# Lots of weights staged four deep, and split at the front of steps six to eight

### Which function is being tuned?

```python
# L0: x + tanh(g) * attention
k = einsum('bdm,mk->bdk', conv1(source, to_k_w, to_k_b), proj_k)     # and v
scores = einsum('bdhn,bdhk->bhnk', qh, kh) / DH ** 0.5
prob = softmax(scores, axis=-1)
msg = conv1(einsum('bhnk,bdhk->bdhn', prob, vh).reshape(b, D, N), merge_w, merge_b)
h = conv1(concatenate([x, msg], axis=1), mlp_w1, mlp_b1)             # batch norm, relu
return conv1(h, mlp_w2, mlp_b2)
# L0 ffn, L1: weights used by every tile of the second phase
x = x + tanh(g_ffn[0]) * einsum('bsd,ed->bse', layernorm(x), identity)
gate_out, up_out = quant_gemm(qg, sg, w_gate), quant_gemm(qu, su, w_up)
out = quant_gemm(qi, si, w_down)
```

### What was edited?

There are four stages instead of two. Lot i uses stage i % 4: the two stages of before, and two in a tile that is free at that time (the space that measured lots used before, for the first eight; the upper half of the first half of IT; then the keys' tile KE). A lot i from the fifth on waits for the split of lot i - 4. A table gives the beat at which each fetch is issued, up to four lots ahead. The splits stand at beats 1 to 8 of step 6 (gate and down), 13 and 14 of step 6 and 1 and 2 of step 7 (up), and 1 to 8 of step 8 (identity).

```diff
--- before.py
+++ after.py
@@ -129,7 +129,11 @@
         MORE = WU[:, 1].rearrange("p t i -> p (t i)").bitcast(F32).rearrange("p (a n) -> p a n", a=2)
         MEASURED = [MORE[:, i, :] for i in range(2)]
 
-        STAGES = [PROJ[:].rearrange("p t k -> p (t k)"), QKW[:]]
+
+        lines = lambda v: [v[:, 0:N], v[:, N:2 * N]]
+        OTHERS = [MEASURED[::-1], lines(IT[:, 0, 4:8, :].rearrange("p t n -> p (t n)").bitcast(F32)),
+                  lines(KE[:].rearrange("p a h e k -> p (a h e k)").bitcast(F32))]
+        stage = lambda i: (PROJ[:].rearrange("p t k -> p (t k)"), QKW[:], *OTHERS[0 if i < 8 else 1 if i < 12 else 2])[i % 4]
 
 
         halves = lambda t: t.rearrange("p c n -> p (c n)").bitcast(F16).rearrange("p (c n t) -> p c n t", n=N, t=2)[:, :, :, 1]
@@ -183,7 +187,7 @@
         sums_in = sem("sums_in"); inverse = sem("inverse"); inv_out = sem("inv_out"); inv_in = sem("inv_in"); msg_scaled = sem("msg_scaled")
         mu_out = [sem(f"mu_out{i}") for i in range(2)]; msg_in = sem("msg_in")
         xr_ready = sem("xr_ready"); x1_out = sem("x1_out")
-        lot_in = [sem(f"lot_in{i}") for i in range(2)]; again_in = [sem(f"again_in{i}") for i in range(2)]
+        lot_in = [sem(f"lot_in{i}") for i in range(2)]; again_in = [sem(f"again_in{i}") for i in range(4)]
         lot_max = sem("lot_max"); max_out = sem("max_out"); max_in = sem("max_in")
         w_scale = sem("w_scale"); w_high = sem("w_high"); w_low = sem("w_low")
         zeros = sem("zeros"); consts = sem("consts"); gates = sem("gates"); w_set = sem("w_set"); bn1 = sem("bn1"); bn2 = sem("bn2")
@@ -253,7 +257,11 @@
         measured_in = lambda s: range(MEASURE * (s - 1), min(MEASURE * s, LOTS)) if 1 <= s < SCALE_STEP else range(0)
 
         IT_LOTS, WG_LOTS, WU_LOTS, WD_LOTS = range(0, 8), range(8, 12), range(12, 16), range(16, 20)
-        SPLITS = ((BATCH - 2, 4, (*WG_LOTS, *WD_LOTS)), (BATCH - 1, 4, (*WU_LOTS,)), (BATCH, 7, (*IT_LOTS,)))
+        SPLITS = ((BATCH - 2, 1, (*WG_LOTS, *WD_LOTS)), (BATCH - 2, 13, (*WU_LOTS[0:2],)), (BATCH - 1, 1, (*WU_LOTS[2:4],)), (BATCH, 1, (*IT_LOTS,)))
+
+        FETCHES = {(BATCH - 3, 9): (0, 1), (BATCH - 2, 0): (2, 3), (BATCH - 2, 3): (4,), (BATCH - 2, 4): (5,), (BATCH - 2, 5): (6,), (BATCH - 2, 6): (7,),
+                   (BATCH - 2, 8): (8,), (BATCH - 2, 9): (9,), (BATCH - 1, 0): (10, 11), (BATCH - 1, 1): (12, 13), (BATCH, 0): (14, 15),
+                   (BATCH, 3): (16,), (BATCH, 4): (17,), (BATCH, 5): (18,), (BATCH, 6): (19,)}
         split_order = [n for _, _, of_step in SPLITS for n in of_step]
 
         def split_at(s, k):
@@ -765,10 +773,11 @@
                     for j in range(2):
                         act.wait_ge(ps_full[j], BEATS * BATCH)
                     act.wait_ge(xw_low, CH * (BATCH - 1))
+                    act.wait_ge(w_low, i)
                 if i == 0:
                     act.wait_ge(w_scale, 5)
-                act.wait_ge(again_in[i % 2], 16 * (i // 2 + 1))
-                nc.scalar.activation(lots[n][2][0], lot_view(STAGES[i % 2], n), ACT.Identity, scale=UP[:, w:w + 1]).then_inc(w_high, 1)
+                act.wait_ge(again_in[i % 4], 16 * (i // 4 + 1))
+                nc.scalar.activation(lots[n][2][0], lot_view(stage(i), n), ACT.Identity, scale=UP[:, w:w + 1]).then_inc(w_high, 1)
 
             def layers(s, k):
                 if k in (6, 10):
@@ -1130,13 +1139,14 @@
                 w, i = lots[n][0], split_order.index(n)
                 if n == WD_LOTS[0]:
                     dve.wait_ge(q_out, 32 * CH * BATCH)
+                    dve.wait_ge(xw_low, CH * (BATCH - 2))
                 elif n == WU_LOTS[0]:
                     dve.wait_ge(w_scale, 5)
                 elif n == IT_LOTS[0]:
                     for j in range(2):
                         dve.wait_ge(ps_full[j], BEATS * BATCH)
                 dve.wait_ge(w_high, i + 1)
-                nc.vector.scalar_tensor_tensor(lots[n][2][1], lot_view(STAGES[i % 2], n), UP[:, w:w + 1], lots[n][2][0],
+                nc.vector.scalar_tensor_tensor(lots[n][2][1], lot_view(stage(i), n), UP[:, w:w + 1], lots[n][2][0],
                                                ALU.mult, ALU.subtract).then_inc(w_low, 1)
 
             def lot_maximum(n):
@@ -1265,15 +1275,19 @@
                     pool.dma_start(lot_view(MEASURED[n % 2], n), lots[n][1]).then_inc(lot_in[n % 2], 16)
 
             def fetch_again(i):
-                if i < LOTS:
-                    n = split_order[i]
-                    if i == 0:
-                        for use in (("source", 0), ("k", 0), ("q", 3)):
-                            j, m = pj_place[(BATCH - 1, *use)]
-                            pool.wait_ge(pj_read[j], m + 1)
-                    elif i >= 2:
-                        pool.wait_ge(w_low, i - 1)
-                    pool.dma_start(lot_view(STAGES[i % 2], n), lots[n][1]).then_inc(again_in[i % 2], 16)
+                n = split_order[i]
+                if i == 0:
+                    for use in (("source", 0), ("k", 0), ("q", 3)):
+                        j, m = pj_place[(BATCH - 1, *use)]
+                        pool.wait_ge(pj_read[j], m + 1)
+                elif i == 2:
+                    pool.wait_ge(w_scale, 1)
+                elif i == 10 or i == 14:
+                    for j in range(2):
+                        pool.wait_ge(ps_full[j], BEATS * (BATCH if i == 14 else BATCH - 1))
+                if i >= 4:
+                    pool.wait_ge(w_low, i - 3)
+                pool.dma_start(lot_view(stage(i), n), lots[n][1]).then_inc(again_in[i % 4], 16)
 
             def share_maxima():
                 pool.wait_ge(lot_max, LOTS + WEIGHTS)
@@ -1350,12 +1364,8 @@
                     fetch(measured_in(s)[measure] + 2)
                 if s == SCALE_STEP and k == 5:
                     share_maxima()
-                before = split_at(s, k - 1) if k else split_at(s - 1, BEATS - 1)
-                if before is not None:
-                    fetch_again(split_order.index(before) + 2)
-                if s == SPLITS[0][0] and k == 1:
-                    for i in range(2):
-                        fetch_again(i)
+                for i in FETCHES.get((s, k), ()):
+                    fetch_again(i)
 
             for s in range(BATCH + 2):
                 for k in range(BEATS):
```

### What does the profiler show before the change?

One profiled execution on the slowest core, in us unless ns is written; L12 is line 12 of the kernel. 1 busy time (PEld: TensorE's weight loads), 2 busy tenths in 40 slices (PEclk: granted clock), 3 DMA queues, 4 the chain that ended last, 5 costly groups with the idle time before them and its releaser, 6 DMA issues. The chain is left out here.

```text
span 1263.9 us, 16429 instructions
## 1 busy us (share of the span) xinstructions
PE 1066.6 (84%) x5888; PEld 551.2 (44%) x5888; DVE 896.2 (71%) x1708; ACT 562.8 (45%) x814; POOL 325.1 (26%) x281
## 2 busy tenths in 40 slices
PE   3366877999999998969694856999999999999955
PEld 3144433444545453423231334555555555555532
DVE  5586579798888987675634426787778788888862
ACT  0113334555555554637451313555554444454541
POOL 3001012233233232232322202223322222233321
PEclk9687788999999998989897978999999999999988
DMA  6443435758594836555433351111121212221000
GB/s 198 127 129 124 127 102 168 223 149 265 154 277 142 258 110 141 138 155 171 139 124 87 117 177 66 51 67 68 67 85 67 68 67 70 88 77 67 34 18 33
DMA packets 77424, 151.56 MB, mean 120 GB/s; under 512 B 28768, under 2 KB 33504, under 8 KB 76320
## 3 DMA queue, kind: packets, MB, share of 16 engines
q1 hardware_dynamic: 59376, 95.71, 24.5%
q10 hardware_dynamic: 12096, 33.58, 8.2%
q0 software_dynamic: 5872, 21.24, 5.4%
HBM read 106.45 MB, written 44.04 MB: 119 GB/s over the span
## 5 line engine op out<-in xcount | busy, mean ns | idle before, releaser
L1079 DVE TENSOR_REDUCE NMAX<-pm 128x4 f32<-128x512 f32 x256 | 164.0, 683 | 86.9 <-PE pm L399 86.4
L730 ACT ACTIVATE PT<-ps,SCALE 128x512 f32<-128x512 f32 x256 | 160.9, 680 | 110.6 <-PE ps L399 108.2
L1507 PE MATMUL t_pa<-IT,t_XT 128*128 128x512 f16 x768 | 174.0, 384 | 1.5 <-DVE t_XT L1851 1.5
L399 PE MATMUL pm<-WU,IT 128*128 128x256 f16 x512 | 88.0, 290 | 43.0 <-DVE NMAX L1079 21.9
L1760 POOL TENSOR_TENSOR t_RSTD<-t_VE,t_MHALF 128x1 f32<-128x1 f32 x48 | 33.3, 693 | 330.1 <-DVE t_VE L1805 330.1
L399 PE MATMUL pw<-INV,W1MP 128*128 128x512 f16 x256 | 91.2, 398 | 31.3 <-DVE MSG L1110 31.3
L1507 PEld LDWEIGHTS t_pa<-IT,t_XT 128*128 128x128 f16 x768 | 75.8, 99 | 87.6 <-issue 3.9
L399 PE MATMUL pw<-XW,W1P 128*128 128x512 f16 x384 | 98.6, 395 | 3.7 <-DVE XR L1127 2.3
L399 PE MATMUL ps<-IT,KE 128*128 128x512 f16 x256 | 79.5, 390 | 20.2 <-ACT PT L730 8.7
L1675 ACT ACTIVATE t_XBF<-t_XB,t_NMR,t_RSTD 128x1024 bf16<-128x1024 f32 x16 | 19.9, 1241 | 170.3 <-DVE t_NMR L1809 170.3
L1330 POOL CAST HH<-H 128x512 f16<-128x512 f32 x64 | 49.7, 777 | 163.1 <-ACT H L751 163.1
(11 more groups left out here) (280 smaller groups left out, 2055.4 us busy)
## 6 DMA issues: line engine op xcount, KB each, us to landing
head_messages<-MU SPq DMA_DIRECT2D x64, 256.0 KB, 3.4
WG<-in_ctx_t ACTq DMA_DIRECT2D x8, 1024.0 KB, 5.1
WD<-in_x ACTq DMA_DIRECT2D x8, 1024.0 KB, 6.1
q_parts<-WD SPq DMA_DIRECT2D x32, 256.0 KB, 2.8
IT<-q_parts SPq DMA_DIRECT2D x64, 128.0 KB, 3.0
XR<-in_x ACTq DMA_DIRECT2D x8, 1024.0 KB, 8.3
MSG<-head_messages SPq DMA_DIRECT2D x16, 512.0 KB
x<-XR ACTq DMA_DIRECT2D x16, 512.0 KB, 3.4
```

Of the source, the lines that this page charges most:

```text
L399: return nc.tensor.matmul(dst, l, r, start=first, stop=last, **kw)
L730: nc.scalar.activation(PT[:, g % 2, 2 * j + e, :], ps[e][:], ACT.Exp, scale=SCALE[:, b % 3:b % 3 + 1]).then_inc(ps_read[e], 1)
L1079: nc.vector.tensor_reduce(NMAX[:, t:t + 2, 2 * p:2 * p + 2], pm[i][:].rearrange("p (t e k) -> p t e k", t=2, k=LAND), AX_X, ALU.max, negat ...
L1507: return nc.tensor.matmul(dst, l, r, start=first, stop=last, **kw)
```

### What were the times without the change?

| | |
|---|---|
| median of 3 runs | 1268.27 us (1266.16 to 1269.27) |
| the profiled execution | 1265.73 us, its span 1263.9 us |
| PE busy | 1066.6 us, 84% of the span |
| DVE busy | 896.2 us, 71% |
| ACT busy | 562.8 us, 45% |
| POOL busy | 325.1 us, 26% |
| PE busy, 500 to 540 us of the span | 39.7 of 40 us |
| PE busy, 540 to 580 us | 29.5 of 40 us |
| PE busy, 620 to 640 us | 12.2 of 20 us |
| PE busy, 660 to 720 us | 38.6 of 60 us |

### What was predicted before the run?

Each attention step was taken to hang on the chain through sums, inverses and scaled messages. Gains of 5 + 2.5 + 5.2 less 3 us gave 9.7 us against 1268.3: 1258.5 us, 1252 to 1264.5 in 8 of 10 cases.

### What happened to the run time?

Change in run time: +0.67%.

The changed kernel takes 1276.48 us (median of 5, 1273.0 to 1276.78) against 1269.27 us (median of 5): the ratio is 1.0067, 95% interval 1.0047 to 1.0086. It is slower by 7.2 us. The profiled execution took 1276.48 us, its span is 1274.7 us, 10.8 us more than that of before.

A forecast was written before the change was run, and what follows sets the result against it.

The forecast's parts named there:

- each step hangs on the chain of sums, inverses and scaled messages: Steps six to eight: softmax sums, inverses through memory, scaled messages, then eight rounds of TensorE, relu and split bound each step.
- The change doesn't touch that transfer: Steps six to eight: the inverses' way through memory, where VectorE idles (7.42 us in step six), is left alone.
- 1 us in all for fetches beside it: Steps six to eight: fetches now beside the inverses' transfer may land it a little later, costing 1 us in all.
- its strongest rival: Crowded fetches delay the inverses 4 to 5 us in each of three steps, ending at 1271 us; slower overall got 0.05.
- a gain of 5 us behind the scaling: Step six: the lot at 563.65 and the next no longer hold up the first two relus, saving 5 us.
- a gain of 2.5 us: Step seven: the lot at 629.23 and a split between the two scalings no longer cost about 2.5 us.
- a gain of 4.7 us as no lot stands between the relus: Step eight: relus two to eight take 15.6 us instead of 20.3, saving 4.7 us.
- 0.5 us from casts on GpSimd: Step eight: GpSimd's casts no longer run beside splits, saving about 0.5 us more.
- Splits ahead of the inversion: Steps six and seven: splits on VectorE before the sums are inverted add about 1 us in each step.
- two splits between the scalings of step eight: Step eight: two added splits between the message scalings are mostly hidden behind GpSimd's casts.
- The lower clock of TensorE at the start of each run of layers: Steps six to eight: TensorE, idle longer before each run of layers, may begin it at the lower clock; no size given.

The follow-up runs named there:

- the kernel with three extra fetches: The kernel before, plus three unread 512 KB fetches at beats 3, 4 and 5 of step 6, splits unmoved: 1270.73 us, ratio 1.0035.

### Why was the prediction wrong?

Forecast were 1258.5 us, 10 us faster; measured was 7.2 us slower (1276.48 against 1269.27 us, ratio 1.0047 to 1.0086). The main cause: the fetches, now issued earlier in each step, run beside the transfers that carry the inverted sums of the softmax through memory, on which each step of the attention phase hangs, and make them late. In step 6 the write of 64 KB took 13.8 us instead of 5.5 and the messages were scaled 21.0 us behind the multiply instead of 14.6; in step 8 18.5 us instead of 15.3. With all 20 fetches cut from 512 to 4 KB and nothing else moved, the changed kernel took 1255.1 us (ratio to the kernel before 0.992), and those two stretches 13.0 and 11.5 us; with only the six cut that are issued beside these transfers in steps 6 and 8, the ratio to the kernel before was 1.0006 instead of 1.0067. With every fetch whole but moved behind the arrival of the inverses (and their splits behind them), it took 1252.4 us, 1.2% less than the kernel before.

Point by point, each step of the prediction and what became of it:

- That each step hangs on the chain of sums, inverses and scaled messages was right, and is why the loss came through it.
- "The change doesn't touch that transfer", with 1 us in all for fetches beside it: this is the step that failed. The transfer's own instructions are untouched, but not its time. From multiply to scaling it grew by 6.4, 0.1 and 3.2 us in steps 6 to 8, 9.7 us together. The prediction named this as its strongest rival, a delay of 4 to 5 us in each step that ends at 1271 us, and gave it too little weight, though the profile before showed the write landing in 5.5 to 8.8 us in steps 6 to 8, and in 2.9 us in step 5.
- Left out of the sum was what the fetches do to the transfers one place earlier. Messages go out to memory and the sums come back from there before the multiply; with four fetches at the front of step 7 and two at that of step 8, the sums could be read 4.7 us after the last message was copied for step 7 (before 2.1) and 4.9 us in step 8 (before 3.0). The multiply came 2.2 and 3.6 us later. How much of this is the fetches' doing isn't shown: in step 8, 1.7 of the 3.6 us are the multiply itself, which ran beside GpSimd's additions, and with all fetches cut to 4 KB the sums came sooner, but that stretch stayed at 13.0 us.
- Step 6, a gain of 5 us behind the scaling from lots that are no longer late: none came (40.2 us, before 39.7). ScalarE's waits of 4.67 and 1.95 us stood there, but beside another wait: with no lot late the first two relus came 8.9 and 16.9 us behind the scaling, before 9.4 and 16.4. VectorE does scaling, split, maxima, scaling in turn in either kernel, and TensorE begins the layers at 1.2 GHz in both (granted clock 0.50): six of its products took 2.74 us where they take 1.46 us at 2.4 GHz. With the fetches and their splits moved behind the inverses no split stands between the scalings, the clock was at 2.4 GHz there, and that stretch took 34.8 us. So 5 us were to be had there, but not by taking away the waits for lots.
- Step 7, a gain of 2.5 us: none (35.4 us, before 34.6), for the same reason: ScalarE's wait of 9.29 us lay beside the wait for the inverses and the scalings behind it. With its lots on time (all fetches cut to 4 KB) the kernel before took 35.5 us there, and 37.9 us in step 6. These two gains, 7.5 us in the sum and -1.2 us measured, are as large an error as the 9.7 us of the transfer, for which the sum had 1: each is 8.7 us.
- Step 8, a gain of 4.7 us as no lot stands between the relus, and 0.5 us from casts on GpSimd: right in size, even low. The relus stand 15.6 us apart from the second to the eighth instead of 20.3, as forecast, and from scaling to second phase 7.5 us were gained. But the place of the splits, to which it was put, has no part in it. The kernel before, with its splits between the relus and its fetches cut to 4 KB, took 41.7 us there, as much as the changed one (41.5). The lots only had to be there in time.
- Splits ahead of the inversion cost about 1 us in each of steps six and seven, and two splits between the scalings of step eight next to nothing: too small to be settled. With all fetches cut to 4 KB the changed kernel and the one before take the same time (1255.1 and 1255.7 us, intervals of some 7 us); from relu to scaling the changed one is 0.5 and 1.0 us longer in steps 6 and 7. In step 8 the first relu came 8.6 us behind the scaling, before 8.3.
- The lower clock of TensorE at the start of each run of layers: it was there (granted clock 0.50 in all three steps), but before the change too. What it gave or took from one kernel to the other wasn't separated.

The Trainium skill, in its page "DMA: Bandwidth & Descriptors", section "Issuing engines are not separate DMA queues", says that transfers issued by the scalar, sync or gpsimd engine all run on the same 16 DMA engines and interleave. The trace agrees: beside fetches issued by GpSimd a write issued by SyncE took 13.8 us, and 5.8 us with these fetches cut to 4 KB.

What stays open: why the extra cost lies in the write of 64 KB and hardly in the read of 512 KB behind it (7.2 us in the changed kernel, before 9.1). The fetches' bulk had mostly landed by then (at 556.1, 557.9 and 559.2 us, the read being issued at 558.9), which fits, but no run moved them on to the read alone. The order in SyncE's queue fits as well: the write of the inverses stands behind a message write of 256 KB that took 14.1 us (before 9.6) and landed 1.4 us before it, the read behind nothing but the write. But in step 8, where the last message write had landed 5 us before it was issued, the write took 11.5 us too (before 8.8). How much of the delay was taken in that queue is open. Nor are the fetches the whole of it: with all of them cut to 4 KB the write still took 5.8, 7.0 and 4.6 us in steps 6 to 8. Each kernel also has only one profile, and single stretches scatter by about 2 us: the kernel with three extra fetches, in which nothing but a wait was added in step 7, had 13.1 and 13.2 us there up to and behind the multiply, the kernel before 10.8 and 15.2. Their sums, 26.3 and 26.0 us, agree better.

### What carries over to other kernels?

Prefetching deeper doesn't only ask for a free buffer, but for a time: look up which small transfer ends on the critical chain, and keep bulk loads out of its window, even where they belong to another queue. Look also at what stands ahead of it in its own queue. A wait of 9 us that stands in the profile is worth nothing if another chain ends at the same moment; compare when the engine would have been held next. An early load can cost as much as a late one: here the best place was right behind the arrival of what is critical, with the use a beat or two later.

### What did the runs show of the hardware?

- A write of 64 KB to memory landed in 1.5 us at best in the changed kernel (over its eight steps; median 3.1 us) and in 13.8 us at worst, beside three fetches of 512 KB, a message write of 256 KB issued 1.8 us ahead of it and a store of 512 KB issued 2.6 us before it landed, while the mean share of the transfer engines between 544 and 567 us was only 0.71. A mean share well under 1 doesn't say that a small transfer gets through.
- In steps 6 and 7 of seven kernels, whatever the fetches, this write landed 0.1 to 1.5 us behind the message write that SyncE had issued before it (547.1 and 547.4 us, 557.5 and 558.9 us, 549.7 and 550.0 us, for three of them in step 6). So a small transfer's time from issue to landing may hold that of the larger one ahead of it; no run varied their order.
- The same multiply of 128 x 128 f32 took 0.29 us on VectorE ahead of GpSimd's two additions and up to 4.05 us beside them, ending within 0.1 us of the end of the second. In step 6 of the kernel before it took 1.57 us and ended within 0.1 us of the end of the first (an addition takes 1.89 us). The Trainium skill, page "SBUF — State Buffer", section "SBUF: two separate sides", says that VectorE, in some of its modes or with two inputs in SBUF, and GpSimd share a pair of ports as an exclusive lock which the one that starts first holds for its whole instruction. The trace agrees in that the multiply's end follows the end of an addition; it doesn't show who held the ports, and in the kernel with three extra fetches the multiply's row begins 0.2 us before the additions'.
- TensorE's granted clock behind the scaling of step 6 was 0.50 (1.2 GHz) for some 10 us in the changed kernel, after TensorE had been idle for 5.78 us; in the kernel before it was 0.50 there too, from 560 to 568 us, after 5.35 us of idle time. With the fetches and splits moved behind the inverses it was 1.00 (2.4 GHz) from 552 us on and the longest idle time up to the layers was 1.98 us. Six products took 2.74 us at the one and 1.46 us at the other, so layers that begin at the lower clock take longer.
